# Layer 1's routed experts: latent projections unfolded, products in pairs of 64-wide tiles

## What was changed

`fc1` and `fc2` are no longer folded into the experts' weights. Per sequence, `latent` forms the 64 latent features, twice, one copy in each half of the partitions; ScalarE copies them to SBUF (`lat`). The first products contract over 64 rows: `routed` issues them in pairs, one of each pair on the upper and one on the lower 64 rows, to two banks. Between the two pairs stand the shared FFN's output of the first two token tiles (`output_opened`) and a product of the scores. The second products (`latent_sums`) write 64 latent features each, in pairs on the left and right 64 columns of the array, into one bank: two partial sums, which ScalarE copies (`lat_out`) and which `routed_output` adds and projects to 128 features, as `fc2` stands twice, one above the other. `hidden` 3 and 4 trade places with products of the scores. The folding at the start is gone.

```diff
@@ -42,7 +42,7 @@
 PARAMS0 = [
     ("table", 1), ("wqk", D), ("bqk", 1), ("gamma0", 1), ("gamma1", 1), ("beta0", 1), ("beta1", 1),
     ("wv_gate", D + E0), ("bv", S), ("corr", NT * E0), ("up", HID),
-    ("fc1", D), ("w1", HID), ("w2", HID), ("fc2", D),
+    ("fc1", D), ("w1", HID), ("w2", NC * LAT), ("fc2", D),
     ("down", HID), ("lora_b", HID),
 ]
 PARAMS1 = [
...
@@ -171,6 +174,11 @@
 
         def value_gate(bank, tiles):
             return bank[:, 0:tiles * VG].rearrange("p (t c) -> p t c", c=VG)
+
+
+        USES = ["h1", "h2", "lat", "h3", "h4", "r1", "r2", "r3", "r4"]
+        NU = len(USES)
+        use = lambda name: USES.index(name) + 1
 
         KB = [(0, 0, 512), (1, 512, 384), (2, 1024, 256), (3, 896, 128)]
         UNITS = [(0, 512), (512, 512), (1024, 256)]
...
-                    nc.scalar.activation(rr[:, a.par, g - 5, :], src, ACT.Relu).then_inc(relu_ok, 1)
+                    nc.scalar.activation(rr[:, a.par, g - 1, :], src, ACT.Relu).then_inc(relu_ok, 1)
+
+            def latent(a):
+                act.wait_ge(hid_ps, NU * a.i + use("lat"))
+                nc.scalar.activation(lat[:, :], G[use("lat") % 2][:, :], ACT.Copy).then_inc(relu_ok, 1)
+
+            def latent_out(b):
+                act.wait_ge(lo_ps, b.i + 1)
+
+                if past(b.i):
+                    act.wait_ge(y_ps, b.i)
+                nc.scalar.activation(lat_out[:, :], BC[0][:, :], ACT.Copy).then_inc(lo_ok, 1)
 
             def square(a, g):
-                act.wait_ge(relu_ok, 8 * a.i + g)
+                act.wait_ge(relu_ok, NU * a.i + use("h%d" % g))
                 if g == 1:
 
                     if past(a.i - 1):
...
@@ -322,19 +341,22 @@
                     if past(a.i):
                         act.wait_ge(v_ok, a.i)
                     nc.scalar.activation(sigv[:, :], vt[:, :], ACT.Sigmoid).then_inc(sigv_ok, 1)
+                    latent(a)
                     square(a, 1)
                     square(a, 2)
-                    relu(a, 3)
-                    relu(a, 4)
+                    relu(a, "h3")
+                    relu(a, "h4")
                     square(a, 3)
                     square(a, 4)
-                    for g in range(NC + 1, 2 * NC + 1):
-                        relu(a, g)
+                    for name in ("r1", "r2", "r3", "r4"):
+                        relu(a, name)
                     act.wait_ge(z_ok, 3 * (a.i + 1))
 
                     if past(a.i - 1):
                         act.wait_ge(y_ps, a.i - 1)
                     nc.scalar.activation(att[:, a.par, :], wsc[:, :], ACT.Erf).then_inc(erf_ok, 1)
+                if on[2]:
+                    latent_out(b)
             over_sequences(act, turn, 2, 3)
             act.wait_ge(layer1_in, 16 * len(for_layer1))
 
@@ -348,30 +370,40 @@
                 pe.matmul(Z[1][:, 0:BIASW - S], tab[:, :], cst0("hot")[0:BUCKETS, S:BIASW], start=True, stop=True
                           ).then_inc(table_ps, 1)
 
-            def folded(pe):
-
-                pe.wait_ge(fold_in, 16)
-                pe.matmul(Y[:, :], prm("fc1")[0:LAT], prm("w1")[0:LAT], start=True, stop=True).then_inc(fold_ps, 1)
-                for c in range(NC):
-                    mm = pe.matmul(BC[0][:, c * P:(c + 1) * P], prm("w2")[0:LAT, c * P:(c + 1) * P],
-                                   prm("fc2")[0:LAT], start=True, stop=True)
-                mm.then_inc(fold_ps, 1)
-
-            def hidden(a, g):
-                bank = G[(9 * a.par + g) % 2]
-                if g == 1:
-
-                    if past(8 * a.i):
-                        pe.wait_ge(relu_ok, 8 * a.i)
-                elif g == 2:
+            def bank_free(a, n):
+
+                if n == 1:
+
+                    if past(NU * a.i):
+                        pe.wait_ge(relu_ok, NU * a.i)
+                elif n == 2:
                     pe.wait_ge(uq_ok, a.i + 1)
                 else:
-                    if past(8 * a.i + g - 2):
-                        pe.wait_ge(relu_ok, 8 * a.i + g - 2)
-                if a.i == 0 and g == NC + 1:
-                    pe.wait_ge(made, 5)
-                w = prm("up")[:, (g - 1) * P:g * P] if g <= NC else w1f[:, (g - 5) * P:(g - 4) * P]
-                pe.matmul(bank[:, :], w, xnT[:, a.par, :], start=True, stop=True).then_inc(hid_ps, 1)
+                    pe.wait_ge(relu_ok, NU * a.i + n - 2)
+
+            def hidden(a, g):
+                n = use("h%d" % g)
+                bank_free(a, n)
+                pe.matmul(G[n % 2][:, :], prm("up")[:, (g - 1) * P:g * P], xnT[:, a.par, :], start=True, stop=True
+                          ).then_inc(hid_ps, 1)
+
+            def latent(a):
+                n = use("lat")
+                bank_free(a, n)
+                if a.i == 0:
+                    pe.wait_ge(latent_in, 16)
+                pe.matmul(G[n % 2][:, :], prm("fc1"), xnT[:, a.par, :], start=True, stop=True).then_inc(hid_ps, 1)
+
+            def routed(a, g):
+
+                for i in range(2):
+                    n, c = use("r%d" % (g + i)), g + i - 1
+                    bank_free(a, n)
+                    if g == 1 and i == 0:
+                        pe.wait_ge(relu_ok, NU * a.i + use("lat"))
+                    lanes = slice(64 * i, 64 * i + 64)
+                    pe.matmul(G[n % 2][:, :], prm("w1")[lanes, c * P:(c + 1) * P], lat[lanes, :], start=True, stop=True
+                              ).then_inc(hid_ps, 1)
 
             def scores(a, kb, bank, lo):
                 w = S - kb * P
@@ -384,37 +416,61 @@
...
+                    pe.wait_ge(lo_ok, b.i)
                 pe.matmul(BC[c % 2][:, :], selb[:, c * P:(c + 1) * P], wT[:, b.par, :], start=True, stop=True
                           ).then_inc(bc_ps, 1)
 
+            def shared(b, t):
+                for c in range(NC):
+                    pe.matmul(Y[:, t * P:(t + 1) * P], hs[:, b.par, c, t * P:(t + 1) * P], prm("down")[:, c * D:(c + 1) * D],
+                              start=(t == c == 0), stop=False, skip_group_check=True)
+
+            def output_opened(b):
+
+                if past(b.i):
+                    pe.wait_ge(x1_ok, b.i)
+                pe.wait_ge(hs_ok, NC * (b.i + 1))
+                if b.i == 0:
+                    pe.wait_ge(rest_in, 16)
+                shared(b, 0)
+                shared(b, 1)
+
             def output(b, t):
 
                 if t == 0:
-
-                    if past(b.i):
-                        pe.wait_ge(x1_ok, b.i)
                     pe.wait_ge(p_ok, b.i + 1)
                     pe.wait_ge(v_ok, b.i + 1)
-                    pe.wait_ge(hs_ok, NC * (b.i + 1))
-                    if b.i == 0:
-                        pe.wait_ge(rest_in, 16)
-                out, q = Y[:, t * P:(t + 1) * P], slice(t * P, (t + 1) * P)
                 for kb, c, w in KB[:t + 1]:
                     lo = c + (t - kb) * P
-                    pe.matmul(out, att[:, b.par, lo:lo + P], v[:, b.par, kb, :], start=(kb == 0), stop=False)
+                    pe.matmul(Y[:, t * P:(t + 1) * P], att[:, b.par, lo:lo + P], v[:, b.par, kb, :], start=False, stop=False,
+                              skip_group_check=True)
+                if t >= 2:
+                    shared(b, t)
+
+            def latent_sums(b):
+
+                pe.wait_ge(rh_ok, NC * (b.i + 1))
+                pe.wait_ge(rw_ok, NC * (b.i + 1))
                 for c in range(NC):
-                    pe.matmul(out, hs[:, b.par, c, q], prm("down")[:, c * D:(c + 1) * D], start=False, stop=False)
-                if t == 0:
-                    pe.wait_ge(rh_ok, NC * (b.i + 1))
-                for c in range(NC):
-                    mm = pe.matmul(out, rh[:, c, q], w2f[:, c, :], start=False, stop=(c == NC - 1))
-                if t == NT - 1:
-                    mm.then_inc(y_ps, 1)
+                    half = slice(64 * (c % 2), 64 * (c % 2) + 64)
+                    mm = pe.matmul(BC[0][half, :], prm("w2")[:, c * LAT:(c + 1) * LAT], rh[:, c, :],
+                                   start=c < 2, stop=c >= 2)
+                mm.then_inc(lo_ps, 1)
+
+            def routed_output(b):
+                pe.wait_ge(lo_ok, b.i + 1)
+                for t in range(NT):
+                    mm = pe.matmul(Y[:, t * P:(t + 1) * P], lat_out[:, t * P:(t + 1) * P], prm("fc2"),
+                                   start=False, stop=True, skip_group_check=True)
+                mm.then_inc(y_ps, 1)
 
             def turn(pe, s, on):
                 a, b = s.back(1), s.back(2)
                 if on[2]:
                     pe.wait_ge(w3_ok, b.i + 1)
+                    if b.i == 0:
+                        pe.wait_ge(made, 3)
 
                     if past(NC * b.i):
                         pe.wait_ge(rw_ok, NC * b.i)
...
@@ -443,7 +497,7 @@
                                        start=True, stop=True)
                     mm.then_inc(v_ps, 1)
                     hidden(a, 2)
-                    hidden(a, 3)
+                    latent(a)
```

(70 more changed lines are left out.)

## The computation

```python
def _L0_ffn_ref(x, gate, corr_bias, w1, w2, fc1_w, fc2_w, up_w, down_w):
    # x is the normalised input; 8 experts, the best 2 of the better of 2 groups, LATENT = INTER = 64
    ...
    lat = xf @ fc1_w.T                               # 128 -> 64
    xs = lat[tok]
    out = jnp.zeros_like(xs)
    for e in range(E):
        he = relu2(xs @ w1[e].T) @ w2[e].T           # 64 -> 64 -> 64, relu2 is relu squared
        out = jnp.where((sorted_eid == e)[:, None], he, out)
    out = out * scores_sorted[:, None]
    comb = jnp.zeros((N, LATENT), out.dtype).at[tok].add(out)
    routed = comb @ fc2_w.T * SCALE                  # 64 -> 128
    shared = relu2(xf @ up_w.T) @ down_w.T           # 128 -> 512 -> 128
    return (routed + shared).reshape(Bv, Sv, D)
...
xn = _layernorm(x, axis=-1)
x = x + _L0_attn_ref(xn, ...) + _L0_ffn_ref(xn, ...)
xn = _layernorm(x, axis=-1)
x = x + _L1_attn_ref(xn, ...) + _L1_ffn_ref(xn, ...)
```

## Where the time went without the edit

| | before |
|---|---|
| median of three runs | 1219.76 us |
| the profiled execution: time, span | 1223.7 us, 1221.9 us |
| mean granted clock of TensorE | 0.948 |
| TensorE matmuls, busy share of the span | 1099.6 us, 90% |
| VectorE, ScalarE, GpSimd | 64%, 49%, 41% |
| routed outputs, line 410 (layer 1) | 512 records, 69.5 us |
| shared FFN's outputs, line 406 (layer 1) | 512 records, 68.5 us |

### Profiler output for the unedited kernel

How to read it: one execution, slowest core, us unless ns; L and a number is a source line. 1 busy time by engine, 2 the same in 40 slices (tenths; PEclk the granted TensorE clock), 3 DMA queues, 4 the chain that set the end, 5 groups by cost and what they waited for, 6 DMA issues and landing times.

```text
span 1221.9 us, 25243 instructions
## 1 busy us (share of the span) xinstructions
PE 1099.6 (90%) x10158; PEld 661.0 (54%) x10158; DVE 777.7 (64%) x1605; ACT 593.5 (49%) x818; POOL 502.2 (41%) x476
## 2 busy tenths in 40 slices
PE   7999999999995565999999999999999999997673
PEld 3667677677674333545555555555554554553331
DVE  5786786786764266667667667667767767654400
ACT  3443443443530201566666566566656566554551
POOL 1443543533533653363364265256247336420000
PEclk9999999999998868999999999999999999996876
DMA  5000000000000323433543443453353454440112
GB/s 184 19 9 10 18 9 10 18 10 9 1 2 6 90 47 73 96 100 86 122 118 93 115 127 91 113 124 97 106 128 100 107 123 113 104 105 30 39 62 63
DMA packets 83307, 87.87 MB, mean 72 GB/s; under 512 B 11527, under 2 KB 65816, under 8 KB 83064
## 3 DMA queue, kind: packets, MB, share of 16 engines
q1 hardware_dynamic: 62696, 55.38, 19.8%
q10 hardware_dynamic: 20496, 30.89, 8.0%
HBM read 42.66 MB, written 34.41 MB: 63 GB/s over the span
## 4 chain that ended last, share of the span: by engine, by line
PE 47%; DVE 6%; DMA 6%; POOL 3%; ACT 3%; issue 2%; ACTq 1%; SPq 0%; POOLq 0%; DVEq 0%
PE l_AVB L1145 13%; PE l_MB L1085 8%; PE l_TB L1128 5%; PE l_G L1200 4%; PE l_X L1223 4%; PE l_MB L1103 3%; DMA head_rows<-l_avs 3%; PE l_TB L1103 3%; DVE l_negmax L1275 2%; DVE l_negmax L1277 2%; ACT l_E L1011 1%; PE l_G L1214 1%; PE l_G L1171 1%; PE l_G L1173 1%; PE l_X L1191 1%
## 5 line engine op out<-in xcount | busy, mean ns | idle before, releaser
L1011 ACT ACTIVATE l_E<-l_TB 128x1024 f32<-128x1024 f32 x310 | 317.7, 1025 | 271.8 <-PE l_TB L1103 270.1
L1275 DVE TENSOR_REDUCE l_negmax<-l_MB 128x2 f32<-128x1024 f32 x124 | 151.7, 1224 | 127.7 <-PE l_MB L1103 127.3
L1085 PE MATMUL l_MB<-l_K,l_Q 48*128 48x512 bf16 x992 | 124.1, 308 | 60.6 <-DMA l_K<-qk_parts 29.1
L1277 DVE TENSOR_REDUCE l_negmax<-l_MB 128x2 f32<-128x768 f32 x124 | 118.7, 957 | 79.3 <-PE l_MB L1103 79.3
L1145 PE MATMUL l_AVB<-l_E,l_V 128*16 128x512 f32 (+3 forms) x2048 | 163.9, 464 | 3.0 <-ACT l_E L1011 2.9
L1085 PEld LDWEIGHTS l_MB<-l_K,l_Q 48*128 48x128 bf16 x992 | 34.0, 94 | 186.8 <-issue 58.8
L936 POOL TENSOR_SCALAR l_mparts<-l_negmax 128x64 bf16<-128x64 f32 x16 | 6.2, 389 | 306.4 <-DVE l_negmax L1280 306.4
L1128 PE MATMUL l_TB<-l_Q,l_K 51*128 51x512 bf16 x992 | 122.2, 304 | 7.9 <-ACT l_E L1011 7.9
L1145 PEld LDWEIGHTS l_AVB<-l_E,l_V 128*16 128x16 f32 x2048 | 55.5, 101 | 98.2 <-issue 78.1
L1280 DVE TENSOR_REDUCE l_negmax<-l_MB 128x4 f32<-128x1024 f32 x62 | 75.8, 1223 | 31.1 <-PE l_MB L1103 31.1
L1103 PE MATMUL l_TB<-l_mask_kq,l_identb 64*128 64x64 bf16 x620 | 94.8, 230 | 0.0
(11 more groups left out here) (180 smaller groups left out, 2284.0 us busy)
## 6 DMA issues: line engine op xcount, KB each, us to landing
head_rows<-l_avs ACTq DMA_DIRECT2D x64, 256.0 KB, 2.6
l_Q<-qk_parts SPq DMA_DIRECT2D x192, 64.0 KB
qk_parts<-l_parts SPq DMA_DIRECT2D x31, 384.0 KB, 2.7
l_K<-qk_parts SPq DMA_DIRECT2D x180, 64.0 KB
l_rope<-l_rope SPq DMA_DIRECT2D x64, 128.0 KB, 2.1
resid<-x SPq DMA_DIRECT2D x16, 256.0 KB, 2.8
l_heads<-head_rows ACTq DMA_DIRECT2D x16, 256.0 KB, 3.8
l_normed<-recip_rows ACTq DMA_DIRECT2D x16, 256.0 KB, 3.3
```

The source lines that it names most:

```text
L1011: nc.scalar.activation(E[:, buf, 1024 * n:1024 * n + 1024], banks[:, :, :].rearrange("p b c -> p (b c)"), ACT.Exp, scale=SCALE).then_inc(e ...
L1085: pe.matmul(banks[:, h % 2, lo:lo + w], Q[rows, m.par, g, qt * P:w], K[rows, m.par, g, 0:w], start=i < 2, stop=False, skip_group_check=True)
L1275: last = red(negmax[:, m.par, 3, h:h + 2], banks[:, :, :], AX.X, ALU.max, negate=True)
L1277: red(negmax[:, m.par, 2, h:h + 2], banks[:, :, 0:384], AX.X, ALU.max, negate=True)
```

## On the chip

The kernel now needs 1.4% less time.

The changed kernel takes 1204.7 us (median of four runs, 1200.27 to 1208.24) against 1220.4 us (median of four). The medians are 15.7 us apart; the ratio that goes with the interval is 0.9859 (0.9827 to 0.9892), by which the gain is 17 us, 13 to 21.

What follows compares the result with a forecast made beforehand. TensorE was taken to bound layer 1: 1.8 us saved less 1.3 us for switches gives 0.5 us per sequence, 8 us in all, plus about 1 us for folding and GpSimd's wait; forecast 1211 us, range 1199 to 1223.

Steps and rivals of the forecast that it cites:

- The saving of the products: Layer 1's routed branch: TensorE cost falls from 7.0 to 5.2 us per sequence with pairs side by side, saving 1.8 us.
- The price of the tile shapes: Layer 1, leaving the full array and returning three times per sequence: six switches at about 0.2 us take back 1.3 us.
- the predicted net of 0.5 us a turn: Layer 1, products' saving of 1.8 us less 1.3 us for switches: 0.5 us per sequence, 8 us in all.
- The order of the output: Folding at the start and wait for GpSimd's last product, with more work ahead of it: about 1 us gained together.
- ScalarE's two copies: Layer 1, two copies of 0.6 us per sequence fit ScalarE's free time; last tiles' output covers the latent sums' copy.
- The other side: Layer 1: a switch costs 0.35 us, six 2.1; loses 0.3 us per sequence, 1225 us; slower by over 0.5%: chance 0.11.

## Afterwards

### Why the prediction was right in its direction and short in its size

**The main cause.** Layer 1 is bound by TensorE (busy 238 of 240 us before, 239 after), and its turn, one per sequence, fell from 22.43 to 21.43 us; fifteen turns give 15.0 us, the last turn, in which TensorE has no other sequence to work on, 3.8 us more. Two things did this, and neither gives all of it alone. The new order of the output with the old full products gave a turn of 22.09 us, 0.34 less (ratio 0.9924, interval 0.9892 to 0.9957); the 64-wide products in pairs take off another 0.66 us on top of it. The same narrow products with the shared FFN's output of the first two tiles back in its old place, and the rest of the new order kept, gave 22.29 us and a time that can't be told from before (ratio 0.9974, interval 0.9930 to 1.0017). Together the two gave 1.00 us a turn, where these two kernels add up to 0.34 + 0.14 = 0.48 us. The narrow products in the whole of the old order were not run.

**The saving of the products: right.** The prediction summed the routed branch at 7.0 us of TensorE per sequence before and 5.2 us after, if the 64-row pairs run side by side. They do: a pair takes 1.06 us, and 1.91 us when both products are put on the same rows, which alone made the turn 23.00 us. The Trainium skill, "TensorEngine Tiling (Array Packing)", Key Properties, says that different tiles can load weights and multiply in parallel; the two durations agree.

**The price of the tile shapes: right, a little high.** The prediction took six changes of shape per turn at about 0.2 us, 1.3 us in all, from one full product in layer 2 that kept the next tile work waiting. Against the kernel with the same order of the output and full products, the turn fell by 0.66 us, so 1.8 - 0.66, about 1.15 us, were paid, 0.19 us a change. A fourth excursion (the latent sums in two places) made the turn 0.35 us longer, 0.18 us a change. At each change the load of the weights starts with its product instead of ahead of it. The Trainium skill, "TensorEngine Tiling (Array Packing)", Key Properties, says that a change of tiling mode drains the engine; the trace agrees, with these 0.18 to 0.19 us. So the predicted net of 0.5 us a turn for the products was 0.66 us.

**The order of the output: the mis-sized term.** The prediction gave "about 1 us" in all to the folding at the start and to the wait for GpSimd's last product, which would have more work ahead of it. The new order alone, with the old products, took 7.7 us off layer 1: 0.34 us in each of fifteen turns (5.1 us) and 3.0 us in the last turn, less 0.3 us of a later start. Before the change TensorE lost, per turn, 0.25 us ahead of the first routed products, which wait for GpSimd, 0.1 us more on these products, whose weights come late, and 0.1 us where the second pair of the experts' first products waited for ScalarE's relu; with the new order 0.1 us of this comes back as a wait for VectorE's normalised input. In the last turn it waited 2.93 us at one place, and then ran at a lower clock, which cost about 1.4 us (last section); with the new order the wait is 1.65 us, and the clock stays up. The mechanism was named rightly, more work ahead of the product that waits for GpSimd; the step that failed is its size, as the wait was taken for a remainder and never added up. Over fifteen turns and the last one it cost, with the late weights, about 5.2 + 2.9 us before, and 1.65 us, all of it in the last turn, is left after.

**What the prediction did not see.** The shared FFN's output between the pairs also covers ScalarE's relus. Without it the second pair waits for them and its two products start 0.49 us apart, so that it takes 1.54 us; together with 0.1 us ahead of the pair and a wait of about 0.4 us for VectorE further on, in place of a shorter one, the turn is 0.86 us longer. This is why the narrow products gain only 0.14 us a turn when the shared output stands in its old place.

**ScalarE's two copies: right.** They cost nothing that the trace shows: the two hidden products behind the latent copy take 1.72 us, as two do in a row, and the projection back to 128 features follows the last output at 0.89 us for eight passes, without a gap.

**The other side.** The prediction's way to a slower kernel was a change of shape at 0.35 us; it costs 0.19 us.

**The sum.** The prediction had 9 us, 8 for the products and 1 for the rest. In the traces layer 1 is 19.2 us shorter: 7.7 us by the order, 10.7 us by the narrow products in the new order (9.9 us in fifteen turns, 0.8 us in the last), and 0.7 us by an earlier start, which is no finding, as two traces of the same beginning differ by 2.4 us. So 6.7 of the 10.2 us that the prediction lacked are the order's term. The measured gain, 15.7 us by the medians and 17 by the ratio, is smaller than 19.2; layer 2 alone differs by up to 12 us between traces, so that 1204.7 us came out only 6 us below the predicted 1211 is in part chance.

**Left open.** How the 0.34 us of the order divide into its parts (the shared output between the pairs, the routed products later) was not run. Layer 2, which is the same code, took between 830.5 and 842.8 us in six traces. The difference of 3.7 us between the traces before and after lies inside that spread and was not followed up.

### What to carry to other kernels

Count an excursion to another tile shape as a price of its own, here 0.35 to 0.4 us for the way out and back, against the 0.86 us that a pair of 64 x 512 f32 products saves by running side by side; products of one shape belong together. Put work that is ready between two pairs that need the same banks: the second pair runs fully side by side only if both of its products are free to start at the same time (starts 0.49 us apart made it 1.54 us instead of 1.06). And add up every wait of the bounding engine over all turns before a new order is called neutral, by the distances between the starts of its products: a row of idle time can count one wait twice, once for the weight loads and once for the products.

### What the runs showed of the hardware

In the kernel before, TensorE's wait of 2.93 us in the last turn was followed by a stretch at a lower granted clock; busy time and granted clock (PEclk, 1.00 is 2.4 GHz) in these stretches:

```profile
core 0: us, PE busy (x) PEld busy (x) DVE busy (x) ACT busy (x) POOL busy (x), PEclk, DMA share, GB/s
372.00:376.00 4.00, 1.07 (x8) 1.07 (x9) 0.69 (x1) 0.00 (x0) 2.88 (x3) 0.96 0.00 0
376.00:379.50 3.50, 3.50 (x20) 3.50 (x20) 0.00 (x0) 0.00 (x0) 0.00 (x0) 0.56 0.00 0
379.50:385.00 5.50, 5.50 (x51) 5.39 (x49) 0.00 (x0) 0.00 (x0) 0.00 (x0) 1.00 0.01 3
```

In the changed kernel the wait is 1.65 us, and the clock stays at its upper level, as it does with the new order and the old products (wait 1.65 us, granted clock 1.00 behind it):

```profile
356.00:360.00 4.00, 2.35 (x21) 1.88 (x21) 1.25 (x2) 0.00 (x0) 3.45 (x3) 1.00 0.00 0
360.00:366.00 6.00, 5.88 (x46) 4.59 (x42) 0.08 (x1) 0.60 (x1) 0.00 (x0) 1.00 0.00 0
```

In the first kernel, 0.56 is a mean mostly of the lower level, 1.2 GHz. There the 20 short passes from 376.15 to 379.79 us took 3.64 us; at the upper level, where eight take 0.89 us, they would take 2.23. So about 1.4 us of the 3.8 us of the last turn, an estimate from these rows, are not the shorter wait but the clock that is no longer lost.
